# A GNN kernel's gathers: GpSimd waits for the landing of a gather group before every second group

### What is the reference?

```python
# layer 0: x in, x out
msg = relu(x[src] + edge_attr)
agg = segment_sum(msg, dst, num_segments=6250)
h   = x + (x + agg)
f   = gelu(bn1(h) @ W1.T + b1) @ W2.T + b2
x   = layernorm(x + bn2(h + f))
# layer 1
m   = gelu((x[src] + edge_attr) @ W1m + b1m) @ W2m + b2m
agg = segment_sum(m, dst, 6250) / max(degree, 1)
u   = gelu(agg @ W1u + b1u) @ W2u + b2u
x   = layernorm(x + layer_norm(x + u))
```

### What was edited?

Before pair n, where n is a multiple of 8 (two groups of 4 pairs), GpSimd waits until both gathers of pair n - 1 have landed. In the first pass this is at n = 8, 16, ... 408, in the second at the same n: 51 waits in each pass. The gathers themselves, the ring and the other waits are as they were.

```diff
@@ -578,7 +578,14 @@
             for n in range(2 * PAIRS):
                 gather(x, lambda g, u: src_0[:, g, u:u + 1], n)
             pool.wait_ge(lists_made, 2)
+            def landed(n, again):
+
+                earlier = 2 * 16 * ROUNDS if again else 0
+                pool.wait_ge(m_in[(n - 1) % ROUND], earlier + 2 * 16 * ((n - 1) // ROUND + 1))
+
             for n in range(2 * PAIRS, M):
+                if n % (2 * PAIRS) == 0:
+                    landed(n, False)
                 if n >= ROUND:
                     pool.wait_ge(pair_summed, n - ROUND + 1)
                 gather(x, lambda g, u: src_p[:, u, g:g + 1], n)
@@ -605,6 +612,8 @@
 
                     pool.wait_ge(xab_out, 32 * C)
                     pool.wait_ge(a_clear, C)
+                if n % (2 * PAIRS) == 0 and n:
+                    landed(n, True)
                 if n >= ROUND:
                     pool.wait_ge(added, M + n - ROUND + 1)
                 gather(y_dram, lambda g, u: src_u[:, u, g:g + 1], n, tile_of(*divmod(n, ROUND)))
```

### What did one profiled run look like?

How to read it: one execution, slowest core, us unless ns; L and a number is a source line. 1 busy time by engine, 2 the same in 40 slices (tenths; PEclk the granted TensorE clock), 3 DMA queues, 4 the chain that set the end, 5 groups by cost and what they waited for, 6 DMA issues and landing times.

```text
span 2201.6 us, 37413 instructions
## 1 busy us (share of the span) xinstructions
PE 1889.6 (86%) x9234; PEld 1557.0 (71%) x9234; DVE 1471.8 (67%) x3208; ACT 1310.7 (60%) x2691; POOL 1632.2 (74%) x1689
## 2 busy tenths in 40 slices
PE   4988888888888888888868999998888899898897
PEld 4867667666767667667657777777777777777776
DVE  4665665665665665666655777777777777777775
ACT  5766665666666666666445566565565565565653
POOL 7777777777777777777477777777777777777773
PEclk9999999999999999999989999999999999999997
DMA  8998998999998998999677777777777777777772
GB/s 254 348 320 280 328 299 292 322 303 309 307 304 287 320 306 301 311 299 312 204 221 212 224 223 222 227 221 225 226 222 223 220 226 221 224 220 220 224 218 74
DMA packets 347352, 566.93 MB, mean 258 GB/s; under 512 B 48104, under 2 KB 213604, under 8 KB 347284
## 3 DMA queue, kind: packets, MB, share of 16 engines
q1 hardware_dynamic: 267098, 347.29, 50.1%
q0 software_dynamic: 79824, 218.08, 31.8%
q10 hardware_dynamic: 362, 0.85, 0.1%
HBM read 499.54 MB, written 66.49 MB: 257 GB/s over the span
## 4 chain that ended last, share of the span: by engine, by line
POOL 53%; issue 18%; PE 13%; DMA 10%; DVE 3%; ACT 1%; DVEq 0%; ACTq 0%; POOLq 0%
POOL m_all L564 53%; DMA m_all<-y_scratch,src_u 5%; DMA m_all<-in_x,src_p 4%; PE bank L999 4%; PE bank L1024 2%; PE bank L896 1%; PE bank L1055 1%; DVE bank L1319 1%; PE bank L969 1%; DMA win_i<-in_dst 1%; PE bank L1072 1%; PE bank L948 1%; PE bank L981 1%; ACT m_all L739 1%; DVE m_all L1307 1%
## 5 line engine op out<-in xcount | busy, mean ns | idle before, releaser
L564 POOL DMA_INDIRECT m_all<-y_scratch,src_u x831 | 810.0, 975 | 258.3 <-issue 238.9
L564 POOL DMA_INDIRECT m_all<-in_x,src_p x816 | 798.1, 978 | 248.6 <-issue 241.3
L999 PE MATMUL bank<-m_all,sel 128*128 128x257 f32 x1664 | 458.9, 399 | 148.2 <-ACT m_all L739 147.3
L1055 PE MATMUL bank<-w1m_sb,e_all 128*128 128x256 f32 x2076 | 523.0, 393 | 0.6 <-issue 0.6
L1307 DVE TENSOR_TENSOR m_all<-bank,m_all 128x512 f32<-128x512 f32 x416 | 285.8, 690 | 289.0 <-DMA m_all<-in_x,src_p 246.8
L999 PEld LDWEIGHTS bank<-m_all,sel 128*128 128x128 f32 x1664 | 301.5, 193 | 248.9 <-ACT m_all L739 136.6
L739 ACT ACTIVATE m_all<-m_all 128x512 f32<-128x512 f32 x416 | 262.0, 630 | 356.6 <-DVE m_all L1307 355.7
L774 ACT ACTIVATE m_hi<-bank 128x512 fp32r<-128x512 f32 x416 | 247.9, 596 | 378.1 <-DVE bank L1319 377.3
L1319 DVE TENSOR_TENSOR bank<-bank,m_all 128x512 f32<-128x512 f32 x416 | 290.1, 697 | 241.2 <-DMA m_all<-y_scratch,src_u 205.8
L1055 PEld LDWEIGHTS bank<-w1m_sb,e_all 128*128 128x128 f32 x2076 | 388.0, 198 | 45.4 <-issue 1.0
L1072 PE MATMUL bank<-m_lo,sel 128*128 128x256 f32 x831 | 267.4, 345 | 118.7 <-DVE m_lo L1325 118.4
(11 more groups left out here) (176 smaller groups left out, 1985.9 us busy)
## 6 DMA issues: line engine op xcount, KB each, us to landing
e_all<-in_edge SPq DMA_DIRECT2D x416, 256.0 KB, 5.2
e_all<-in_edgeT SPq DMA_DIRECT2D x208, 256.0 KB, 3.9
ez<-in_edgeT SPq DMA_DIRECT2D x104, 384.0 KB, 5.0
z_scratch<-zc SPq DMA_DIRECT2D x104, 384.0 KB, 6.4
e_all<-z_scratch SPq DMA_DIRECT2D x104, 256.0 KB, 3.5
e_all<-in_edgeT SPq DMA_DIRECT2D x104, 128.0 KB
e_all<-z_scratch SPq DMA_DIRECT2D x104, 128.0 KB
m_all<-y_scratch,src_u POOLq DMA_INDIRECT x831, 3.6
```

What stands on the lines that cost most here:

```text
L564: pool.indirect_dma_start(out=m_sb[n % ROUND][:, t, :], out_offset=None, in_=table, in_offset=bass.IndirectOffsetOnAxis(ap=sources(g, u), ...
L999: return pe.matmul(psum[:, 0:D + 1], selection[:, u, :].bitcast(F32), m_all[:, slot, u % 2, 0:D + 1], start=(u == 0), stop=(u == TILES - 1 ...
L1055: last = pe.matmul(z_bank(s)[:, t * D:(t + 1) * D], eT_sb[s % ERING][:, k, t * P:(t + 1) * P], w1m_sb[:, k, :], start=(k == 0), stop=(k == ...
```

### How fast was the old version?

| | us |
|---|---|
| median of 3 runs | 2202.78 |
| profiled execution, own time | 2203.37 |
| its span in the trace | 2201.6 |
| PE (TensorE matmul) busy | 1889.6 (86%) |
| PEld (weight load, beside PE) busy | 1557.0 (71%) |
| DVE (VectorE) busy | 1471.8 (67%) |
| ACT (ScalarE) busy | 1310.7 (60%) |
| POOL (GpSimd) busy | 1632.2 (74%) |
| DMA engines busy, 30 to 1070 us | 91 to 92% |
| DMA engines busy, 1110 to 2160 us | 76% |

### Did it help?

Run time went up by 14.1%.

The changed kernel takes 2510.77 us (median of 10 runs, 2506.26 to 2537.03) against 2204.38 us for the kernel before (10 runs, 2198.49 to 2208.69). The ratio of the two is 1.1412, with a 95% interval of 1.1379 to 1.1445: slower by 306 us, or 3.0 us for each of the 102 new waits.

A forecast was written before the change was run, and what follows sets the result against it. The prediction took GpSimd's gathers to pace both passes; 102 new waits add 51 x 3.2 + 51 x 2.6 = about 296 us to 2202.78 us. It forecast 2505 us, range 2435 to 2590.

The forecast's parts named there:

- GpSimd is the pacing engine: Both passes: gathers of 975 to 978 ns plus 0.30 us of issue make about 2108 of the 2202.78 us.
- Nothing gives a pause back: Both passes: VectorE and TensorE already keep up, gathers resume at their old distance, so about 296 us stay lost.
- VectorE already stood waiting for rows: Before the change VectorE waits for rows to land, 246.8 us in the first pass and 205.8 us in the second.
- GpSimd hardly ever waited for a free slot: Before the change the constant issue time follows 1591 gathers, so GpSimd practically never waits for a free ring slot.
- The size of a pause: At each of 102 new waits: 3.2 us lost in the first pass, 2.6 us in the second.
- a landing time of 4.2 and 3.6 us: Issue to landing per pass: 4.2 us taken for the first, above the overall median 3.9; 3.6 us for the second.
- plus 0.3 us: At each new wait: an estimated 0.3 us for the semaphore and the restart.
- the 1.28 us that would have passed anyway: At each new wait: the usual distance from one gather to the next, 1.28 us, subtracted from the wait.
- The reading that the time counts from the start: Landing time counted from the gather's start; if from its end, 0.95 us more each, 97 us.
- a little from emptier DMA engines: Both passes: a little of the lost time may come back through emptier DMA engines; no size given.

### Why was the prediction right?

**The main cause.** The forecast was 2505 us, with a range of 2435 to 2590; measured were 2510.77 us. GpSimd's indirect gathers, the DMAs that fetch the source rows, set the pace of both passes, and the new waits make it stand still 102 times until the last gather before each of them has landed. The trace of the changed kernel shows it: 350.3 us of idle time ahead of gathers, ended by a gather's landing, none of which was there before. Less the 30.6 us of issue time in their places and 16.8 us of small savings (10.9 in the gathers, 2.1 between the passes, 3.8 at the end), it is 302.9 us, and the span grew by 302.1 us. With the same 102 waits set on a pair four back, which had landed by then, the kernel took 2203.16 us, as before the change (2203.48).

**GpSimd is the pacing engine: right.** The prediction read this from gathers at 975 to 978 ns with a constant 0.30 us of issue behind them, which fill about 2108 of 2203 us, although GpSimd is "busy" for only 74% and TensorE for 86%. Sparing TensorE 831 matmuls of the changed kernel's second pass, and with them 52 us of busy time, left it at 2518.03 us. TensorE's mean granted clock, between its levels of 1.2 and 2.4 GHz, was 0.965 of the upper before the change, 0.92 after it and 0.902 with fewer matmuls. It was lower where TensorE was busy for less of the span (86%, 80%, 78%), and with fewer matmuls neither the lower clock nor the spared work moved the total.

**Nothing gives a pause back: right.** The signs were that VectorE already stood waiting for rows (247 and 206 us) and that GpSimd hardly ever waited for a free slot. With twice the waits, ahead of every group, the kernel took 2844.0 us in its one run, and the loss went from 306 to 641 us. A ring of 16 slots helps only when it is filled with landed rows. Here it had free slots, and the engine that fills it was the slow one.

**The size of a pause: near, by terms that were partly lucky.** The prediction took 3.2 us new per wait in the first pass and 2.6 us in the second: a landing time of 4.2 and 3.6 us counted from the gather's start, plus 0.3 us, less the 1.28 us that would have passed anyway. Measured less the issue time, they are 3.49 and 2.79 us. The reading that the time counts from the start was right: in the chain of the changed kernel a 4.97 us landing begins with the gather's start, and the next gather follows 0.26 us after it. Worked back from the pauses (pause + 0.95 - 0.26), the gathers that were waited for took 4.48 and 3.78 us to land on average, so the landing times were the terms set too low. The pauses are 320 us new, against 296 in the sum; the 16.8 us of small savings took most of that back. The prediction had no term for them (it named a little from emptier DMA engines, without a price), and what made them is not shown. Its sum also gives 2202.78 + 296 = 2499 us, and the 6 us up to its 2505 have no term.

That 4.2 us came so near is luck. It was estimated from a median over both passes. The first pass alone had a median of 5.5 us before the change, and 4.4 us after it, when its DMA engines moved 265 GB/s in place of 308. With 5.5 us in its place the sum would have been 51 x 1.3 = 66 us larger, near 2565 us. Neither median is that of the gathers that matter, though. The profile gives a landing for only part of the gathers, 415 of 1663 before and 1040 after, and before the change for none of those that the new waits are for. In the first pass the mean landing differed between the recorded pair slots of the ring, from 3.9 to 6.1 us before. In the one slot recorded in both traces it fell from 6.1 to 5.1 us, so landings did get quicker there. By how much they did for the gathers waited for is not shown.

**What the price is not.** It is not the wait instruction, as the run with waits four pairs back shows. It is not a restart price of the gathers: behind a pause they go on at 0.95 us with 0.30 us of issue. It is not a limit of the DMA engines, whose busy share fell from 91 to 92% to 82 to 83% in the first pass and from 76% to 68 to 69% in the second. With the wait set on a pair two back, the loss was 35 us (2238.71 us), since 2.5 us of each landing then pass under two more gathers.

The Trainium skill, "DMA: Bandwidth & Descriptors", section "Anatomy of one DMA — SWDGE (gpsimd) path", fits such a transfer as 2.0 us plus bytes / 436e3, an estimate of 2.3 us for a gather of 128 rows of 1 KB. The traces of this kernel before and after the change show a minimum of 2.7 us and medians by pass of 3.5 to 5.5 us under its load, so the measured times decide. The same section puts most of the fixed part down to completion and not to setup. The traces agree so far as some 3 us of a landing of some 4 us pass after the gather's own 0.95 us; how much of them is the move and how much its completion they do not show. With gathers issued every 1.25 us, about three are under way at once (an estimate, 4 / 1.25), and a wait for the last one gives that overlap up.

### What carries over to other kernels?

On the engine that paces a kernel, a wait for the landing of its own last transfer costs the landing time plus a short restart, less the usual distance of two issues (here 4.48 + 0.26 - 1.25 = 3.49 us in the first pass), every time, and a deep ring doesn't help when it isn't full. If such an order is needed, wait for a transfer issued long enough ago: here four pairs back was free and two back cost 35 us. To find the pacing engine, add the constant gap between its instructions to its busy time, and look whether its consumers wait for it.

### What I had not expected of the hardware

- The landing time of a gather went with the load. The first pass's median was 5.5 us at 304 to 308 GB/s, 4.4 us at 261 to 265 GB/s, and 3.8 us at 229 GB/s with a wait ahead of every group, though the gathers with a recorded landing are not the same ones in the three traces. All the same, the pauses with twice the waits were no shorter (3.98 us after 3.79). The gathers waited for took 0.95 + 3.98 - 0.26 = 4.67 us there on average, where the median was 3.8; in the changed kernel the two were 4.48 and 4.4. A median over the pass is therefore not a safe measure for the last gather of a group, and why the last ones land later is left open.
- The second pass had hardly any pause with the wait two pairs back, 0.7 us in all, where subtraction left 0.23 us for each of 51 waits. That is small, and no run here explains it.
